# Another order in the head of a two-layer graph kernel: graph 3's queries and values between graph 2's values and attention, graph 0's second layer ahead of graph 3's turns

### Which function is being tuned?

```python
def _L0_gnn_ref(x, adj, Wq, Wk, Wv, Wo, bo, gamma, beta):      # layer 0
    scale = 1.0 / math.sqrt(d_out)
    Q = x @ Wq
    K = x @ Wk
    V = x @ Wv
    sc = jnp.einsum('bld,bmd->blm', Q, K) * scale
    mask = adj == 0
    sc = jnp.where(mask, -jnp.inf, sc)
    all_inf = jnp.all(mask, axis=-1, keepdims=True)
    sc = jnp.where(all_inf, 0.0, sc)
    w = jax.nn.softmax(sc, axis=-1)
    out = jnp.einsum('blm,bmd->bld', w, V)
    y = x + out @ Wo + bo
    return layer_norm(y, gamma, beta)

def _L1_gnn_ref(adj, hid, W, b, gamma, beta):                   # layer 1
    residual = hid
    direct_list = []
    for j in range(DIRECTIONS):                                 # 2
        mask = (adj == j + 1).astype(hid.dtype)
        weight = mask / (jnp.sum(mask, axis=-1, keepdims=True) + EPSILON)
        direct_list.append(jnp.einsum('bnm,bmd->bnd', weight, hid))
    out = jnp.concatenate(direct_list, axis=-1)
    out = out @ W + b
    out = jax.nn.relu(out)
    out = out + residual
    return _layer_norm(out, gamma, beta)

x = _L0_gnn_ref(x, adj, L0_gnn_Wq, ..., L0_gnn_beta)            # x: 32 x 256 x 256, float32
x = _L1_gnn_ref(adj, x, L1_gnn_W, ..., L1_gnn_beta)             # adj: 32 x 256 x 256, int32
```

### What was edited?

In the head, TensorE's queue now holds graph 3's query ahead of graph 2's turn, and graph 3's values between that turn and graph 2's attention, where they stood behind graph 0's neighbours and graph 3's scores. Graph 0's z product stands ahead of graph 3's turn instead of behind it. Graph 1's neighbours go through a new function that does the high part of both chunks before the low part of either. Graph 2's attention writes its second tile to BZ1, as BV now holds graph 3's values at that time, and graph 3's values have other buffers for their parts. The queues of ScalarE and VectorE are reordered to match. The work is the same in kind and amount, and the steady loop's code is not touched.

```diff
@@ -112,7 +112,7 @@
             return BN1 if g == 1 else BS
 
         def o_bank(g, t):
-            return BZ0 if (g, t) == (1, 0) else BZ1 if g in (0, 1) and t == 1 else (o_end if g == LAST else o_ps)[t]
+            return BZ0 if (g, t) == (1, 0) else BZ1 if g in (0, 1, 2) and t == 1 else (o_end if g == LAST else o_ps)[t]
 
         def o_order(g):
             return range(T)
@@ -124,7 +124,7 @@
             return first_part(0) if g in (1, 3, HEAD + 1) else (xT_hi, xT_lo)
 
         def v_pair(g):
-            return first_part(1) if g == 0 or g >= HEAD and g % 2 else (v_hi, v_lo)
+            return first_part(1) if g in (0, 3) or g >= HEAD and g % 2 else (v_hi, v_lo)
 
         o_end = [BQ, BS]
 
@@ -528,6 +528,20 @@
                                  pT_lo_set, p + c + 1)
                     mm.then_inc(o_made, 1)
 
+            def neighbours_first(g):
+
+                pe.wait_ge(masks_set, J * (g + 1))
+                pe.wait_ge(nb_lo_set, C * g)
+                for n, part in enumerate((h_hi, h_lo)):
+                    pe.wait_ge((h_hi_set, h_lo_set)[n], g + 1)
+                    for d in range(C):
+                        for m in range(T):
+                            mm = pe.matmul(nb_ps[d][:, :], part[:, m, d * P:(d + 1) * P],
+                                           maskT[:, g % 2, m, :, :].rearrange("p j n -> p (j n)"),
+                                           start=(n == 0 and m == 0), stop=(n == 1 and m == T - 1))
+                        if n == 1:
+                            mm.then_inc(nb_made, 1)
+
             def neighbours_late(g):
 
                 pe.wait_ge(masks_set, J * (g + 1))
@@ -603,25 +617,25 @@
             pe.wait_ge(pT_lo_set, 2)
             scores(0, 2)
             values(0, 2)
+            query(0, 3)
             turn_prob(0, 2)
-            query(0, 3)
+            pe.wait_ge(v_lo_set, 3)
+            values(0, 3)
+            pe.wait_ge(y0_set, 2 * T)
             attention(0, 2)
             pe.wait_ge(masks_set, J)
             for d in range(C):
                 nb_chunk(0, 0, d)
             pe.wait_ge(pT_lo_set, 3)
             scores(0, 3)
-            pe.wait_ge(y0_set, 3 * T)
-            values(0, 3)
             query(0, HEAD)
-            turn_prob(0, 3)
             pe.wait_ge(w1_ready, 1)
             pe.wait_ge(nb_hi_set, C)
+            pe.wait_ge(y0_set, 3 * T)
             for t in range(T):
                 z_tile(0, 2, t)
-            pe.wait_ge(masks_set, 2 * J)
-            for d in range(C):
-                nb_chunk(0, 1, d)
+            turn_prob(0, 3)
+            neighbours_first(1)
             attention(0, 3)
             scores(0, HEAD)
             z_tiles(0, 1)
@@ -821,10 +835,11 @@
             float_mask(0, 0, 0)
             exponentials(0, 2)
             value_hi(0, 2)
+            query_hi(0, 3)
+            h_high(0, 0)
             prob_hi(0, 2)
-            h_high(0, 0)
             float_mask(0, 0, 1)
-            query_hi(0, 3)
+            value_hi(0, 3)
             squares(0, 0, 1)
             act.wait_ge(v_made, 3)
             x_hi(0, HEAD)
@@ -836,10 +851,9 @@
                 neighbour_hi(0, 0, d)
             float_mask(0, 1, 1)
             exponentials(0, 3)
-            value_hi(0, 3)
-            prob_hi(0, 3)
             query_hi(0, HEAD)
             h_high(0, 1)
+            prob_hi(0, 3)
             squares(0, 0, 2)
             edge_mask(0, 4)
             act.wait_ge(ln_in[1], 32)
@@ -1148,38 +1162,38 @@
             attention_residual(0, 1, 1)
             score(0, 2, 0)
             score(0, 2, 1)
+            x_lo(0, 3)
             attention_residual(0, 1, 0)
-            x_lo(0, 3)
             degrees(0, 0)
+            value_lo(0, 2)
             masks(0, 2, 0)
-            value_lo(0, 2)
+            query_lo(0, 3)
             prob_lo(0, 2)
-            masks(0, 2, 1)
-            query_lo(0, 3)
             dve.wait_ge(q_lo_set, 4)
             x_turned(0, 4)
+            value_lo(0, 3)
+            masks(0, 2, 1)
             row_sums(0, 2)
             attention_residual(0, 2, 1)
             attention_residual(0, 2, 0)
             x_lo(0, HEAD)
+            for d in range(C):
+                neighbour_lo(0, 0, d)
             score(0, 3, 0)
             score(0, 3, 1)
-            for d in range(C):
-                neighbour_lo(0, 0, d)
-            value_lo(0, 3)
-            prob_lo(0, 3)
             query_lo(0, HEAD)
-            next_turned(0, HEAD + 1)
             degrees(0, 1)
             dve.wait_ge(b1_in, 16)
             z_first(0, 0, 0)
             z_second(0, 0, 0)
             masks(0, 3, 0)
-            masks(0, 3, 1)
+            prob_lo(0, 3)
+            next_turned(0, HEAD + 1)
             z_first(0, 0, 1)
             z_second(0, 0, 1)
             for t in range(T):
                 relu_residual(0, 0, t)
+            masks(0, 3, 1)
             for d in range(C):
                 neighbour_lo(0, 1, d)
             score(0, HEAD, 0)
```

### What does the profiler show before the change?

The page is one execution under the profiler, slowest core; times in us unless marked ns, Lnnn a source line. Parts: engine busy times, 40 slices in busy tenths (PEclk is TensorE's granted clock), DMA queues, the critical chain, the costliest instruction groups (busy, mean ns, idle before and its releaser), DMA issues.

```text
span 360.0 us, 10078 instructions
## 1 busy us (share of the span) xinstructions
PE 347.6 (97%) x2626; PEld 331.9 (92%) x2626; DVE 333.5 (93%) x1101; ACT 330.3 (92%) x840; POOL 307.3 (85%) x387
## 2 busy tenths in 40 slices
PE   7999999999999999999999999999999999999991
PEld 6998999999999999999999999999999999999780
DVE  2888789999999999999999999999999999989886
ACT  3678889999999999999999999999999999989963
POOL 0266588999999999999999999999999989989974
PEclk9999999999999999999999999999999999999996
DMA  7848366687667666775766677576667768653203
GB/s 207 231 117 175 91 170 169 151 195 187 183 169 189 174 173 172 175 188 161 192 174 178 157 187 189 156 192 179 182 161 182 172 167 181 182 152 89 61 12 105
DMA packets 134983, 58.75 MB, mean 163 GB/s; under 512 B 101168, under 2 KB 134960, under 8 KB 134960
## 3 DMA queue, kind: packets, MB, share of 16 engines
q1 hardware_dynamic: 133312, 57.31, 62.9%
q10 hardware_dynamic: 1648, 1.18, 1.0%
HBM read 34.60 MB, written 15.47 MB: 139 GB/s over the span
## 4 chain that ended last, share of the span: by engine, by line
PE 70%; ACT 7%; POOL 5%; DVE 5%; issue 4%; DMA 4%; SPq 3%; DVEq 0%; ACTq 0%; POOLq 0%
PE bank L386 15%; PE bank L382 15%; PE bank L383 15%; PE bank L439 12%; PE bank L459 3%; PE bank L463 3%; PE bank L458 3%; DMA prob_blocks<-prob_scratch 3%; ACT square L676 2%; SPq L259 1%; ACT prob L707 1%; ACT y L663 1%; DMA wk_s<-in_L_gnn_Wk_dram 1%; SPq L274 1%; ACT maskT L686 1%
## 5 line engine op out<-in xcount | busy, mean ns | idle before, releaser
L663 ACT ACTIVATE y<-y,affine 128x256 f32<-128x256 f32 x122 | 66.3, 594 | 4.3 <-POOL affine L1282 4.3
L383 PE MATMUL bank<-w_hi,nb_hi 128*128 128x256 f32 x248 | 64.3, 282 | 0.0
L382 PE MATMUL bank<-w_lo,nb_hi 128*128 128x256 f32 x248 | 64.1, 281 | 0.0
L676 ACT ACTIVATE square<-y,ln_sum 128x256 f32<-128x256 f32 x122 | 61.3, 504 | 2.4 <-DVE y L964 0.9
L1319 POOL TENSOR_TENSOR x_bo<-x_s,bo_r 128x512 f32<-128x512 f32 x32 | 41.5, 1297 | 13.5 <-DMA bo_r<-in_L_gnn_bo_dram 10.3
L923 DVE TENSOR_SCALAR_CACHE_REDUCE mask_n<-adj_s 128x256 bf16<-128x256 int32 x128 | 51.0, 406 | 0.3
L386 PE MATMUL bank<-w_hi,nb_lo 128*128 128x256 f32 x248 | 49.8, 282 | 0.6 <-DVE nb_lo L909 0.6
L1276 POOL TENSOR_TENSOR rstd<-var_eps,minus_half 128x2 f32<-128x2 f32 x64 | 44.5, 696 | 5.0
L383 PEld LDWEIGHTS bank<-w_hi,nb_hi 128*128 128x128 f32 x248 | 46.7, 188 | 0.0
L382 PEld LDWEIGHTS bank<-w_lo,nb_hi 128*128 128x128 f32 x248 | 46.7, 188 | 0.1
L1306 POOL TENSOR_TENSOR h_lo<-h,h_hi 128x512 fp32r<-128x512 f32 x31 | 40.2, 1298 | 6.3 <-ACT h_hi L735 6.1
(11 more groups left out here) (160 smaller groups left out, 1234.4 us busy)
## 6 DMA issues: line engine op xcount, KB each, us to landing
adj_s<-in_adj_dram SPq DMA_DIRECT2D x32, 256.0 KB, 3.0
x_s<-in_x_dram SPq DMA_DIRECT2D x32, 256.0 KB, 2.9
x_blocks<-in_x_dram SPq DMA_DIRECT2D x126, 64.0 KB, 2.4
out_dram<-y SPq DMA_DIRECT2D x31, 256.0 KB, 2.2
prob_scratch<-prob SPq DMA_DIRECT2D x27, 256.0 KB, 2.2
prob_blocks<-prob_scratch SPq DMA_DIRECT2D x108, 64.0 KB, 2.2
mask_t<-mask_n SPq DMA_TRANSPOSE x64, 3.0
w_s<-in_L_gnn_W_dram SPq DMA_DIRECT2D x1, 512.0 KB, 5.1
```

The lines of the kernel that those rows point to most:

```text
L382: pe.matmul(dst, a_hi, b_lo, start=(n == 0), stop=False)
L383: pe.matmul(dst, a_hi, b_hi, start=False, stop=False)
L663: act.activation(y, y, ACT.Identity, bias=affine[:, g % 2, layer, 0, t:t + 1], scale=affine[:, g % 2, layer, 1, t:t + 1]).then_inc(norm_se ...
L676: act.activation(square[:, T * layer + t, :], ends(layer, g)[t][:, 0:D] if g >= late(layer) else y[:, t, :], ACT.Square, scale=-float(D), ...
```

### How fast was the old version?

| what | value |
|---|---|
| time, median of 3 runs | 363.49 us (361.31 to 364.3) |
| the profiled execution's own time | 361.85 us |
| its span | 360.0 us |
| mean granted TensorE clock | 0.992 of full speed |
| TensorE matmul busy | 347.6 us (97%) |
| TensorE weight load busy | 331.9 us (92%) |
| VectorE busy | 333.5 us (93%) |
| ScalarE busy | 330.3 us (92%) |
| GpSimd busy | 307.3 us (85%) |
| chain that ended last, TensorE's share | 70% |

### What was expected?

TensorE was taken to bound the kernel where the change acts; 0.15 - 0.1 + 0.2, about 0.3 us won from 363.49 us, gave 363.2 us, part of it perhaps swallowed by the loop. The range was 361.2 to 364.6 us.

### Faster or slower?

Change in run time: +0.40%.

The kernel after takes 364.08 us (median of 22 runs, 362.18 to 368.11) where the kernel before takes 362.56 us (22 runs beside those, 360.99 to 365.18): the ratio is 1.0040, with a 95% interval of 1.0020 to 1.0059. The change costs about 1.5 us, where a gain of 0.3 us was forecast. Two slow executions of the kernel after (368.11 and 367.79 us) are left out of the ratio.

A forecast was written before the change was run, and what follows sets the result against it.

The forecast's parts named there:

- the first wait: TensorE's 0.77 us idle until 28.91 for graph 2's probabilities; with graph 3's query first, about 0.15 us was to be won.
- 0.1 lost behind it: Graph 2's attention after graph 3's values: its low part, now behind query and hidden copies, may cost 0.1 us back.
- The second wait: TensorE's 0.41 us at z of graph 1 for low neighbours; length about kept, ScalarE releasing first, 0.2 us in the sum.
- The way to the slower side that was named: ScalarE's and VectorE's rows behind the moved copies slip, the loop starts with GpSimd and ScalarE late: about 364.8 us.

### Why was the prediction wrong?

**The failed step.** The prediction said that the work stays the same, that only two named waits of TensorE can change, and added up what the moved products and copies do to them: 0.15 us won at the first wait, 0.1 lost behind it, 0.2 won at the second. It put at nothing, without a reason, that the diff moves the masks of graph 2's and graph 3's second row tiles to a later place in VectorE's queue, and who else waits for masks: SyncE, whose queue is in order. The DMAs that come late by this are the main cause of the loss: in the profiled execution, whose span is 1.8 us longer, they make 1.69 us, and in the kernel before the same lateness of graph 2's masks, and nothing else, cost 2.8 us. How much of the 1.5 us between the medians is theirs is less sure; averages over all the runs put it near half, as told below, and the rest stays with every edit.

**How the masks cost it.** The second masks of graph 2 end near 34.7 us and not 32.0. SyncE waits for them before it issues the transposing DMAs of the masks, and behind these stand an adjacency load, two small ones and the blocks of graph 5's x, which need no mask at all. The blocks were asked for at 39.36 and not 36.96. VectorE stood 1.33 us for them (0.64 before), and behind them in its queue stood graph 3's second masks and the low part of graph 1's neighbours, so TensorE's z of graph 1 went on at 49.02 and not 47.77. Graph 3's masks then held SyncE a second time, and the adjacency load behind their transposes held the queue for 1.96 us (0.58 before). The chain of work that ended last in the kernel after, around 47 to 64 us (start, us, what), runs through that queue and not through TensorE:

```profile
47.80 1.20 SPq L289
...
49.03 1.27 SPq L289
...
50.35 1.96 SPq L284
...
52.35 0.47 SPq L254
...
52.86 3.47 DMA prob_scratch<-prob
...
57.69 2.33 DMA prob_blocks<-prob_scratch
...
62.68 0.59 DVE pT_lo L923
...
63.31 0.50 PE bank L386 x2
```

The probabilities of graph 4 were ready at 50.44, when ScalarE's last read for them (begun at 50.25) ended, and their store was requested at 52.86; TensorE waited 0.74 us for them at the end of this chain. In the kernel before their store went at 49.21. The Trainium skill, "DMA: Bandwidth & Descriptors", section "Anatomy of one DMA — SWDGE (gpsimd) path", says that DMA engines don't wait on semaphores and that a wait is held by the issuing sequencer ahead of dispatch. This trace agrees for SyncE's queue: a store whose data was there stood 2.4 us behind transposes and loads that it doesn't depend on.

**What shows it.** Put late in the kernel before, with TensorE's order untouched and into time that VectorE had idle, the two masks of graph 2's second row tile made that kernel 2.8 us slower (364.47 against 361.67 us, ratio 1.0073, 1.0046 to 1.0100), with a 2.67 us wait of VectorE for the blocks. With graph 2's or graph 3's second masks put early again in the kernel after, neither of TensorE's two waits for late DMAs is in the trace: from graph 2's query to graph 2's neighbours TensorE needed 0.29 and 0.28 us more than before and not 1.26. As one of two profiles of the unedited kernel lacks these waits as well, the times have to decide. With graph 3's masks early the kernel took 361.85 us against 361.67, which is no measurable difference. With only the load of the blocks moved ahead of the transposes, and the masks as late as ever, it took 362.40 us where the kernel after, measured beside it, took 362.92; no single edit's interval is clear of that of the kernel after. Taken together they just are: in the mean the 32 executions of the kernel after lie 1.2 us over those of the kernel before beside them, and the 72 of the kernels with masks or blocks early 0.6 us, a difference of 0.6 us (an estimate from the recorded times, with a 95% interval of about 0.0 to 1.2).

**How sure the sizes are.** In the profiled execution of the kernel after the parts add up: 0.95 us for the late blocks (1.26 less the 0.31 that its other profiled execution shows), 0.3 us for the new order itself, 0.74 us for the late probabilities, and some 0.24 us back by the end; its span is 1.8 us longer. Another execution of the same kernel, 362.04 us, had only the 0.3 in the head and 0.47 us in the loop. The two DMA waits came in one profiled execution and not in the other, and the medians, 1.5 us over the kernel before on one occasion and 0.96 on the next, probably mix both; how often each comes isn't shown. The waits for probabilities aren't the late masks' alone: with graph 2's and graph 3's second masks both early in the kernel after, one of 0.57 us came at 73 us, and the kernel before has one of 0.4 later on. Nor was it shown why the kernel with the load of the blocks early and ScalarE's high neighbours copied ahead of the norm took 363.24 us against 361.76, with none of these waits above 0.5 us in its trace: that stays open.

**The first wait, small but mis-sized.** The prediction held that graph 3's query, set first, would wait for graph 3's low x until 28.68 and start near 28.75. It started at 28.81, after 0.68 us, where TensorE stood 0.77 us before: the wait changed its owner, as said. But attention then stood for its low probabilities, and graph 0's neighbours started at 33.93, where the old order gives 33.81 (32.38 and the 1.43 us of the values product now ahead of them). A gain of 0.05 us had been put there, and it was a loss of 0.12.

**The second wait, of the wrong sign.** The prediction put ScalarE's high part of graph 1's neighbours near 45.8 us, 1.2 later than before, and TensorE 0.3 us ahead. It was made from 46.09 on, 1.5 later, and TensorE was 0.05 us ahead. So even where no DMA is late, z of graph 1 goes on at 48.09 and not 47.77, a loss of 0.3 us instead of a gain of 0.2. The reason for the late high part is in ScalarE's rows of the kernel after:

```profile
42.15 0.60 ACT L733 ACTIVATE pT_hi<-bank 128x512 fp32r<-128x512 f32 x1 [1.19 <-PE bank L514]
...
45.09 1.10 ACT L677 ACTIVATE y<-y,affine 128x256 f32<-128x256 f32 x2 [0.45 <-POOL affine L1296]
46.09 1.05 ACT L743 ACTIVATE nb_hi<-bank 128x512 fp32r<-128x512 f32 x2
```

Graph 3's turn stands behind graph 0's z now, so ScalarE waits 1.19 us for it; squares, GpSimd's affine, the norm and only then the high neighbours follow. With the high neighbours copied ahead of the norm the 0.3 us was gone in two traces at graph 2's neighbours (0.04 us more than before and 0.01 less). But in the middle of the loop these two were 0.35 and 0.38 us behind the kernel before, hardly less than the 0.40 to 0.49 us of the traces of the new order with ScalarE's copy in its place and no wait for a late DMA. So the new order costs some 0.4 us in the loop whichever place that copy has; why stays open.

**What was right.** In the kernel before TensorE bounds the head, with 1.2 us of named waits between 18 and 60 us to win back, and no change of over 1% came of it. That 364.08 us lies within the 361.2 to 364.6 us that were stated is no merit of the sum: that range stood around a median of three executions, 363.49 us, and 22 executions of the kernel before have 362.56. The way to the slower side that was named, ScalarE's and VectorE's rows slipping, had the right side but not the road: it was SyncE's queue.

### What carries over to other kernels?

An instruction moved within one engine's queue has to be followed to every engine that waits for it, the DMA-issuing queue first: requests there are in order, so a late semaphore holds loads and stores that have nothing to do with it. Before and after such a move, read SyncE's timeline beside the compute engines', and put loads without a dependence ahead of those that wait. And a step whose data land just when they are needed shows in one profile and not in the next: profile the same kernel twice before a wait for a DMA is called its property.

### What did the runs show of the hardware?

Two executions of the same kernel differed in the time from request to landing of the four block loads (3.7 us and 3.2 us at the median) and in the time that two transposing DMAs held SyncE's queue (2.97 and 2.50 us). The request of one 256 KB adjacency load right behind graph 3's transposes held the queue for 1.65 to 1.96 us in four traces in which these transposes were requested at 46.3 to 47.8 us, and for 0.58 or 0.59 us in the four in which they were requested at 43.1 to 44.9 us; but it held for 0.58 and 0.59 us in two more with transposes at 47.26 and 46.74, so lateness alone doesn't decide it. At the start of the program TensorE waited between 0.28 and 0.92 us for the first weights, by which the executions are shifted against each other; comparing absolute times between traces needs that taken out.
